# Attention stacks of 72 rows at a pitch of nine in place of 96 rows at a pitch of twelve, without the zero fills

## The chip, the cores and the metric

The kernel runs on one core of one Trainium2 chip. The metric is the device time of one execution in microseconds, taken as the median of the runs. The program is written by hand: every engine has its own instruction stream, and semaphores order the streams among each other.

## The reference

The reference takes two sequences of 512 tokens with 128 features through two layers. Each layer has an attention over a context of 154 tokens (16 heads of 8 features), and a feed-forward part with a mixture of experts; the first layer also has a causal self-attention of the 512 tokens. What matters here is the score product of each of the three attentions. In the first it is

```python
att = jnp.einsum('bhsd,bhtd->bhst', q, k) / jnp.sqrt(jnp.float32(d))   # d = 8
att = jnp.where(pad_mask == 0, jnp.float32(-1000000000.0), att)
att = jnp.where(subsq_mask == 0, jnp.float32(-1000000000.0), att)
prob = jax.nn.softmax(att, axis=-1)
out = jnp.einsum('bhst,bhtd->bhsd', prob, v)
```

and the two others have the same shape of product, with d = 8 as well.

## The kernel before, in words

**Stacks.** A score is a sum over only 8 features, so most rows of TensorE's array would be idle. The kernel uses them for precision: queries and keys are f32 numbers, each of which is split into three bf16 parts (high, middle, low). The nine products of a query part with a key part are laid over each other as rows of one contraction. For each head, `QA` (queries) and `KS` or `K1` (keys) hold a stack: product number `at` (0 to 8) of feature d lies in row `at + PITCH * d`. With `STACK = 96` and eight features `PITCH` is 12, so that rows 0 to 8 of each group of twelve are used and rows 9 to 11 hold zeros. Three more rows behind the stack (`STACK` to `TOP`) hold the three parts of the negated row maximum on the query side and ones on the key side, which subtracts the maximum within the product.

**From projection to stack** (`stack_dmas`, lines 385 to 401). A projection lies in PSUM with the features and heads over 128 partitions. ScalarE copies it to `f32T` (L700, L711) and casts the high part (`hi_part`, L660). VectorE makes the two other parts (`split`: L1261, L1262, L1263). Then SyncE issues nine transfers per stack from `parts` to the stack: three of the high part behind `hi_ready`, and six behind `split_ready`. One transfer writes 8 rows (one for each feature), each with 16 heads times 512 (or 308) bf16.

**Attention.** An item is four heads of one sequence. For each head, `s_job` (L922) multiplies rows 0 to STACK of the stacks for the maxima alone, VectorE reduces them (L1270), the maxima are split, transposed (L932), copied (L692) and sent by a transfer (L548, `QA<-nrows`) into the rows behind the stack. `t_job` (L953) then forms the transposed scores with rows 0 to TOP, ScalarE takes the exponential (L684), and `pass_v` (L976) multiplies by the values. The order of these jobs is fixed by slots written out by hand.

**Start.** SyncE first loads the inputs (L478 to L485), then issues the nine transfers of the context keys' stack (`SP_K0`), the nine of the first sequence's queries (`SP_Q0[0]`), four that write ones behind the key stacks (L496), and the nine of the second sequence's queries (`SP_Q0[1]`); then the first `QA<-nrows`. VectorE meanwhile normalises X (`normalise`, L1251), splits, casts the identity (L1514), takes the statistics of the second sequence (L1241, L1244), makes the masks (L1518 to L1525), and splits again.

**Fills.** GpSimd writes constants: it zeroes rows 0 to 95 of all the stacks (`zero_rows`, L569), sets ones in `V0`, `V1`, `VS` and `tail`, and zeroes `w_tail` and `tail`. Some of SyncE's transfers wait for these fills by `pool_fills`.

```python
STACK = 96
TOP = STACK + 3
PITCH = STACK // HD
```

Of the kernel before, what the change touches and what calls it, by code (L numbers as in the profile page):

```python
# [36 lines left out]
F32 = mybir.dt.float32  # L37
# [7 lines left out]
B, S, D = 2, 512, 128  # L45
H, HD = 16, 8
# [6 lines left out]
TB = S // P  # L53
QUADS = H // 4
ITEMS = B * QUADS
STACK = 96
TOP = STACK + 3
PITCH = STACK // HD
NEG = -float(2 ** 100)
# [126 lines left out]
def run_all(work):  # L186
    for _ in work:
        pass


def build(nc, early, late, consts, vecs, bs1, ws2, b2, bs2, bv, rscale, pad_mask, sub_mask, x, out):
    with ExitStack() as ctx:
        def sb(name, shape, dt=F32):
            return ctx.enter_context(nc.sbuf_tensor(name, shape, dt))

        def sem(name):
            return ctx.enter_context(nc.semaphore(name))
# [30 lines left out]
        QA = sb("QA", [P, B * H * S], BF16)  # L228
        KS = sb("KS", [P, B * H * S], BF16)
# [27 lines left out]
        K0_AT, K0_N = H * S, H * B * SC  # L257
        K0 = KS[:, K0_AT:K0_AT + K0_N].rearrange("p (h s) -> p h s", h=H)
        K1f = K1[:, :, :].rearrange("p h s -> p (h s)")
# [30 lines left out]
        def tiles(b):  # L290

            return slice(TB * b, TB * b + TB)
# [13 lines left out]
        pool_fills = sem("pool_fills")  # L306
# [78 lines left out]
        def stack_dmas(e, k, which):  # L385

            if k == SP_K0:
                dst, src, q_side = lambda at: K0[at:STACK:PITCH, :, :], lambda i: parts[:, k % 4, i, 0:B * SC], False
            elif k == SP_K1:
                dst, src, q_side = lambda at: K1[at:STACK:PITCH, :, :], lambda i: parts[0:KV * HD, k % 4, i, 0:B * SC], False  # L390
            else:
                q_side = k < SP_SELF or k >= SP_Q1 or k % 2 == 0
                b = SP_Q0.index(k) if k < SP_SELF else k - SP_Q1 if k >= SP_Q1 else (k - SP_SELF) // 2
                stack = QAv if q_side else KSv
                dst, src = lambda at: stack[at:STACK:PITCH, b, :, :], lambda i: parts[:, k % 4, i, :]
            for part in which:
# [72 lines left out]
        TAIL_BANK, GT_BANK = 5, 7  # L469


        FILL_K0, FILL_QA0, FILL_QA1, FILL_V, FILL_K1, FILL_KS0, FILL_KS1, FILL_W_TAIL, FILL_TAIL, FILL_VS, FILL_ALL = range(1, 12)


        @block.sync
        def _(sp):
            x_v = x.rearrange("b (t p) d -> b p t d", p=P)
            sp.dma_start(X[:, tiles(0), :], x_v[0]).then_inc(in_x[0], 16)  # L478
            sp.dma_start(we[:, :], early).then_inc(in_early, 16)
            sp.dma_start(vec[:, :], vecs).then_inc(in_vec, 16)  # L480
            sp.dma_start(cst[:, :], consts).then_inc(in_const, 16)
            sp.dma_start(sub_i, sub_mask.rearrange("(t p) k -> p t k", p=P)).then_inc(in_mask, 16)
            sp.dma_start(pad_i, pad_mask.partition_broadcast(P)).then_inc(in_mask, 16)
            sp.dma_start(X[:, tiles(1), :], x_v[1]).then_inc(in_x[1], 16)
            sp.dma_start(bv_b[:, :], bv.partition_broadcast(P)).then_inc(in_bv, 16)  # L485

            sp.wait_ge(pool_fills, FILL_K0)
            stack_dmas(sp, SP_K0, range(3))
            sp.wait_ge(pool_fills, FILL_QA0)
            stack_dmas(sp, SP_Q0[0], range(3))  # L490

            sp.wait_ge(ones_ready, 1)
            rest = (B * H * S - K0_AT - K0_N) // 8
            for stack, n, w in ((KS[STACK:TOP, K0_AT:K0_AT + K0_N], H, B * SC), (KS[STACK:TOP, 0:K0_AT], H, S),
                                (KS[STACK:TOP, K0_AT + K0_N:], 8, rest), (K1f[STACK:TOP, :], KV, B * SC)):
                sp.dma_start(stack.rearrange("p (a w) -> p a w", w=w),  # L496
                             ones_b[STACK:TOP, 0:w].unsqueeze(1).to_broadcast([3, n, w])).then_inc(stack_fill, 16)
            sp.wait_ge(pool_fills, FILL_QA1)
            stack_dmas(sp, SP_Q0[1], range(3))

            def keys1():
                yield
                sp.wait_ge(pool_fills, FILL_K1)
                for part in range(3):
                    stack_dmas(sp, SP_K1, (part,))
                    yield

            def load_weights():

                for piece in range(LATE_PIECES):  # L510
                    lo, hi = (N_LATE * (piece + i) // LATE_PIECES for i in range(2))
                    sp.dma_start(wl[:, lo:hi], late[:, lo:hi]).then_inc(in_late, 16)
                    for _ in range(4):
                        yield
                sp.wait_ge(pool_fills, FILL_W_TAIL)
                sp.dma_start(w_tail[0:HE, :], ws2).then_inc(in_tail, 16)
                sp.dma_start(w_tail[HE:HE + E1, :], b2).then_inc(in_tail, 16)
                sp.dma_start(w_tail[96:97, :], bs2).then_inc(in_tail, 16)
                sp.dma_start(bs1_c[:, :], bs1).then_inc(in_tail, 16)
                sp.dma_start(rs_b[:, :], rscale.partition_broadcast(P)).then_inc(in_tail, 16)  # L520
                yield

            def prep_self(b):
                for _ in range(8):
                    yield
                sp.wait_ge(pool_fills, FILL_KS1)
                stack_dmas(sp, SP_SELF + 2 * b, (0,))
                yield
                stack_dmas(sp, SP_SELF + 2 * b, (1, 2))
                stack_dmas(sp, SP_SELF + 2 * b + 1, (0,))  # L530
                yield
                stack_dmas(sp, SP_SELF + 2 * b + 1, (1, 2))
                yield

            def prep_cross1(b):
                for _ in range(5):
                    yield
                stack_dmas(sp, SP_Q1 + b, range(3))
                yield

            def attention_slot(slot):

                if slot not in MAX_IN:
                    return
                N = MAX_IN[slot]
                _, b, g = place(N)
                sp.wait_ge(nrows_ready, N + 1)
                sp.dma_start(QAv[STACK:TOP, b, 4 * g:4 * g + 4, :].rearrange("p h (t c) -> p (h t) c", c=P),  # L548
                             nrows[:, N % 2, :]).then_inc(max_rows[N % 2], 16)

            run_slots(FIRST_SLOTS, attention_slot, [(START_KEYS1, keys1()), (START_WEIGHTS, load_weights()), (START_SELF[0], prep_self(0)),
                                              (START_SELF[1], prep_self(1))])
            run_all(prep_cross1(0))
            for slot in LAST_SLOTS[:TB]:
                attention_slot(slot)
            run_slots(LAST_SLOTS[TB:], attention_slot, [(START_CROSS1, prep_cross1(1))])
            out_v = out.rearrange("b (t p) d -> b p t d", p=P)
            for b in range(B):
                sp.wait_ge(x_final, b + 1)
                sp.dma_start(out_v[b], X[:, tiles(b), :]).then_inc(written, 16)  # L560
            sp.wait_ge(written, 16 * B)


        @block.gpsimd
        def _(pool):
            fills = [0]

            def fill(view, value, last=True):
                ins = nc.gpsimd.memset(view, value)  # L569
                if last:  # L570
                    fills[0] += 1
                    ins.then_inc(pool_fills, 1)

            def zero_rows(stack):

                fill(stack.bitcast(F32), 0.0)

            zero_rows(KS[0:STACK, K0_AT:K0_AT + K0_N])
            zero_rows(QA[0:STACK, 0:H * S])
            zero_rows(QA[0:STACK, H * S:])  # L580
            pool.wait_ge(pool_fills, fills[0])
            pool.wait_ge(pool_fills, fills[0])
            fill(V0[:, :, :, :, HD], 1.0, last=False)
            fill(V1[:, :, :, :, HD], 1.0)
            pool.wait_ge(pool_fills, fills[0])
            zero_rows(K1f[0:STACK, :])
            pool.wait_ge(pool_fills, fills[0])
            zero_rows(KS[0:STACK, 0:K0_AT])
            zero_rows(KS[0:STACK, K0_AT + K0_N:])
            pool.wait_ge(pool_fills, fills[0])  # L590
            fill(w_tail[:, :], 0.0)
            pool.wait_ge(pool_fills, fills[0])
            fill(tail[64:P, :], 0.0)
            pool.wait_ge(pool_fills, fills[0])
            fill(VS[:, :, :, HD], 1.0)
            pool.wait_ge(pool_fills, fills[0])
            fill(tail[96:97, :], 1.0)
            for b in range(B):

                pool.wait_ge(wo_used, b + 1)  # L600
                nc.gpsimd.tensor_tensor(X[:, tiles(b), :], X[:, tiles(b), :], Y[:, tiles(b), :], ALU.add)\
                    .then_inc(base_ready, 1)
# [1040 lines left out]
```

## Time and profile before

| | us |
|---|---|
| runs | 414.04, 414.5, 418.12 |
| median | 414.5 |
| the profiled execution | 417.97 |
| its span | 416.2 |

The span is the time from the first to the last instruction that the profile shows; the rest of the execution's 417.97 us lies around it. The times in all the rows below come from this one execution, which was 3.47 us longer than the median. Start times are counted from the span's start. A busy share is that of an engine's own row, and engines overlap: of five shares none says by itself what the end waits for. The chain of waits is followed back from the last instruction, and each piece is what released the next one.

### The profile page before, as it was taken

What the parts mean: (1) busy time and instruction counts of PE and PEld (TensorE: products, weight loads), DVE (VectorE), ACT (ScalarE), POOL (GpSimd) and SP (SyncE); (2) the same over time, 40 slices, a digit from 0 to 9 for tenths busy, and PEclk for the clock granted to TensorE, in tenths of its full rate; (3) what the DMA queues carried; (4) which work ended last, traced back from release to release, by engine and by line L of the source; (5) the groups of instructions that cost most, each with busy time, mean ns of one, the idle gap of its engine ahead of it and who ended that gap; (6) DMA issues with size and microseconds to landing.
All of it is one profiled execution on the core that took longest, in us unless ns stands there. A gap on an engine that the chain in (4) does not pass through costs nothing.

```text
span 416.2 us, 6144 instructions
## 1 busy us (share of the span) xinstructions
PE 341.9 (82%) x2244; PEld 179.5 (43%) x2244; DVE 231.5 (56%) x708; ACT 216.4 (52%) x447; POOL 19.7 (5%) x18
## 2 busy tenths in 40 slices
PE   2576999978717979599988885998877999899796
PEld 0344555543203444244454323473463343433464
DVE  6967556661407679277776303055286666861651
ACT  2241666678601586266656728418504677676531
POOL 9700000000000000000010001000000000000000
PEclk9975999999955699699999999999995589999789
DMA  6333233000430004200000000000300300000000
GB/s 209 94 101 110 74 103 100 5 4 1 128 101 0 1 19 141 74 4 1 3 2 4 2 2 0 0 2 0 113 2 3 115 4 2 3 4 0 0 27 25
DMA packets 17031, 16.42 MB, mean 39 GB/s; under 512 B 2557, under 2 KB 16234, under 8 KB 17002
## 3 DMA queue, kind: packets, MB, share of 16 engines
q1 hardware_dynamic: 17002, 16.04, 12.7%
q8 instruction: 18, 0.29, 0.3%
q14 instruction: 11, 0.09, 0.1%
HBM read 4.78 MB, written 0.52 MB: 13 GB/s over the span
## 4 chain that ended last, share of the span: by engine, by line
PE 57%; DVE 16%; ACT 10%; DMA 7%; SPq 5%; issue 4%; ACTq 0%; DVEq 0%
PE PS L976 11%; PE PS L953 10%; PE PS L922 6%; SPq L401 5%; DVE nmax L1270 4%; PE PS L1102 4%; DMA QA<-nrows 4%; PE PS L1120 3%; PE PS L955 3%; PE PS L986 3%; PE PS L1098 2%; ACT PR L684 2%; PE PS L1174 2%; DVE Y L1251 2%; PE PS L883 2%
## 5 line engine op out<-in xcount | busy, mean ns | idle before, releaser
L1270 DVE TENSOR_REDUCE nmax<-PS 128x2 f32<-128x308 f32 (+4 forms) x256 | 113.3, 479 | 78.2 <-PE PS L926 39.4
L684 ACT ACTIVATE PR<-PS 96x512 f32<-96x512 f32 (+4 forms) x256 | 122.2, 513 | 57.7 <-PE PS L957 32.2
L922 PE MATMUL PS<-KS,QA 96*128 96x154 bf16 (+4 forms) x256 | 66.8, 291 | 16.9 <-issue 10.3
L953 PE MATMUL PS<-QA,KS 99*128 99x512 bf16 (+1 forms) x192 | 64.0, 337 | 14.5 <-DMA QA<-nrows 9.0
L922 PEld LDWEIGHTS PS<-KS,QA 96*128 96x128 bf16 x256 | 26.5, 105 | 53.2 <-DVE nmax L1270 23.8
L976 PE MATMUL PS<-PR,V 96*9 96x512 f32 x256 | 36.0, 637 | 0.6 <-ACT PR L684 0.6
L953 PEld LDWEIGHTS PS<-QA,KS 99*128 99x128 bf16 (+1 forms) x192 | 20.8, 108 | 32.7 <-ACT PR L684 14.4
L926 PE MATMUL PS<-causal_b,ident_b 128*128 128x128 bf16 x128 | 30.5, 239 | 0.0
L674 ACT ACTIVATE O<-PS 128x512 f32<-128x512 f32 x24 | 14.2, 594 | 28.7 <-PE PS L976 28.4
L953 PE MATMUL PS<-QA,K 99*96 99x512 bf16 x64 | 28.1, 457 | 1.2 <-ACT PR L684 1.2
L957 PE MATMUL PS<-causal_tb,ident_b 128*128 128x128 bf16 x128 | 28.2, 222 | 0.0
L1292 DVE RECIPROCAL rden<-PS 128x16 f32<-128x16 f32 x24 | 6.2, 257 | 34.3 <-PE PS L986 34.0
L976 PE MATMUL PS<-PR,VS 128*9 128x512 f32 (+3 forms) x256 | 24.1, 449 | 1.4 <-ACT O L674 1.4
L955 PE MATMUL PS<-msk_t,ident_b 96*96 96x512 bf16 x64 | 25.1, 392 | 0.0
L816 ACT ACTIVATE PR<-PS 128x512 f32<-128x512 f32 x26 | 15.0, 598 | 19.3 <-PE PS L1098 9.7
L924 PE MATMUL PS<-msk,ident_b 128*128 128x154 bf16 x128 | 24.9, 244 | 0.0
L922 PE MATMUL PS<-K,QA 96*128 96x154 bf16 x128 | 21.6, 263 | 4.0 <-issue 1.4
L1472 DVE SCALAR_TENSOR_TENSOR X<-PS,G,X 128x96 f32<-128x96 f32 x32 | 10.2, 318 | 19.9 <-PE PS L1120 19.0
L922 PEld LDWEIGHTS PS<-K,QA 96*128 96x128 bf16 x128 | 12.5, 112 | 18.2 <-issue 7.3
L692 ACT ACTIVATE nrows<-PS 48x128 bf16<-48x128 bf16 x24 | 6.4, 266 | 24.7 <-PE PS L932 24.7
L1098 PE MATMUL PS<-yT,wl 128*128 128x512 f32 x36 | 17.6, 608 | 1.9 <-ACT PR L816 1.9
L1102 PE MATMUL PS<-PR,wl 128*128 128x512 f32 x40 | 18.5, 597 | 0.5 <-ACT PR L816 0.5
(162 smaller groups left out, 462.3 us busy)
## 6 DMA issues: line engine op xcount, KB each, us to landing
QA<-parts SPq DMA_DIRECT2D x54, 128.0 KB
wl<-in_late SPq DMA_DIRECT2D x4, 665.5 KB, 4.1
KS<-parts SPq DMA_DIRECT2D x18, 128.0 KB
KS<-parts SPq DMA_DIRECT2D x9, 77.0 KB
cst<-in_consts SPq DMA_DIRECT2D x1, 552.0 KB, 6.3
X<-in_x SPq DMA_DIRECT2D x2, 256.0 KB, 5.0
out_x<-X SPq DMA_DIRECT2D x2, 256.0 KB, 2.3
QA<-nrows SPq DMA_DIRECT2D x24, 12.0 KB
```

Source lines behind the costliest of these rows:

```text
L401: e.dma_start(dst(at), src(part)).then_inc((stacked if part < 2 else stacked3)[k], 16)
L684: nc.scalar.activation(PRv[0:rows, N % 2, hh, at:at + S - q0], bank(T_BANKS[tj % 2], rows, S - q0, q0), ACT.Exp).then_inc(probs, 1)
L922: last = mm(bank(bk, P, w, w * i), q, keys, start=True, stop=layer == CROSS1)
L924: last = mm(bank(bk, P, w, w * i), ident_b[:, :], msk[:, b, t, :], start=False, stop=True)
L926: last = mm(bank(bk, P, P, P * t), ident_b[:, :], causal_b[:, :], start=False, stop=True)
L953: last = mm(bank(bk, rows, S - q0, q0), keys, QAv[0:TOP, b, h, q0:S], start=True, stop=layer == CROSS1)
L955: last = mm(bank(bk, rows), ident_b[0:KT, 0:KT], msk_t[:, b, S * j:S * j + S], start=False, stop=True)
L957: last = mm(bank(bk, rows, P, q0), ident_b[:, :], causal_tb[:, :], start=False, stop=True)
L976: last = mm(PS[32 * head:32 * head + HD + 1, PV_BANK, q0:S], v, PRv[0:rows, N % 2, head, at:at + S - q0], start=j == 0, stop=j == len(jobs ...
L1098: last = mm(bank(bk), W(w, chunks[0]), yT[:, tokens(b)], start=True, stop=True)
L1102: last = mm(bank(bk), W(w, chunks[i]), HB[:, s, :], start=i == 0, stop=i == len(srcs) - 1)
L1270: nc.vector.tensor_reduce(nmax[:, N % 2, at:at + len(ts)], PS[:, S_BANKS[sj % 3], 0:w * len(ts)].rearrange("p (t k) -> p t k", k=w), AX.X, ...
```

## The change

`STACK` becomes 72, which is nine rows for each of eight features. `PITCH` follows as 9 and `TOP` as 75. The zero rows between the products are gone, so that every row of a stack is written by a transfer, and the six fills of the stacks are left out, with the waits of SyncE for them. The other fills keep their order, with new numbers.

```diff
-STACK = 96
+STACK = 9 * HD
 TOP = STACK + 3
 PITCH = STACK // HD
...
-        FILL_K0, FILL_QA0, FILL_QA1, FILL_V, FILL_K1, FILL_KS0, FILL_KS1, FILL_W_TAIL, FILL_TAIL, FILL_VS, FILL_ALL = range(1, 12)
+        FILL_V, FILL_W_TAIL, FILL_TAIL, FILL_VS, FILL_ALL = range(1, 6)
...
-            sp.wait_ge(pool_fills, FILL_K0)
             stack_dmas(sp, SP_K0, range(3))
-            sp.wait_ge(pool_fills, FILL_QA0)
             stack_dmas(sp, SP_Q0[0], range(3))
...
-            sp.wait_ge(pool_fills, FILL_QA1)
             stack_dmas(sp, SP_Q0[1], range(3))
...
-                sp.wait_ge(pool_fills, FILL_K1)
                 for part in range(3):
                     stack_dmas(sp, SP_K1, (part,))
                     yield
...
-                sp.wait_ge(pool_fills, FILL_KS1)
                 stack_dmas(sp, SP_SELF + 2 * b, (0,))
...
-            def zero_rows(stack):
-
-                fill(stack.bitcast(F32), 0.0)
-
-            zero_rows(KS[0:STACK, K0_AT:K0_AT + K0_N])
-            zero_rows(QA[0:STACK, 0:H * S])
-            zero_rows(QA[0:STACK, H * S:])
-            pool.wait_ge(pool_fills, fills[0])
-            pool.wait_ge(pool_fills, fills[0])
             fill(V0[:, :, :, :, HD], 1.0, last=False)
             fill(V1[:, :, :, :, HD], 1.0)
-            pool.wait_ge(pool_fills, fills[0])
-            zero_rows(K1f[0:STACK, :])
-            pool.wait_ge(pool_fills, fills[0])
-            zero_rows(KS[0:STACK, 0:K0_AT])
-            zero_rows(KS[0:STACK, K0_AT + K0_N:])
             pool.wait_ge(pool_fills, fills[0])
             fill(w_tail[:, :], 0.0)
```

GpSimd's stream at the program's start, before (names are the filled tiles, behind them partitions and elements; `L1636` are the constants that every program sets):

```order
L1636 MEMSET const-uint8-127 128x1
L564 UNCONDITIONAL_BRANCH [waits barrier_Pool_Activation_PE_DVE_SP_gather]
L569 MEMSET KS 96x2464
L569 MEMSET QA 96x4096 x2
L569 MEMSET V 96x64 [waits pool_fills]
L569 MEMSET V 96x16
L569 MEMSET K 96x616 [waits pool_fills]
L569 MEMSET KS 96x4096 [waits pool_fills]
L569 MEMSET KS 96x1632
L569 MEMSET w_tail 128x128 [waits pool_fills]
L569 MEMSET tail 64x512 [waits pool_fills]
```

and in the changed kernel:

```order
L1617 MEMSET const-uint8-127 128x1
L559 UNCONDITIONAL_BRANCH [waits barrier_Pool_Activation_PE_DVE_SP_gather]
L564 MEMSET V 96x64
L564 MEMSET V 96x16
L564 MEMSET w_tail 128x128 [waits pool_fills]
L564 MEMSET tail 64x512 [waits pool_fills]
```

The six fills of `KS`, `QA` and `K` are gone, and the small ones follow the constants at once.

SyncE's stream of the first stacks in the changed kernel, to be read against the same transfers of before, of which the first of each stack had `pool_fills` among its waits:

```order
L401 DMA KS<-parts 8x16x308 [waits hi_ready]
L401 DMA KS<-parts 8x16x308 x2
L401 DMA KS<-parts 8x16x308 [waits split_ready]
L401 DMA KS<-parts 8x16x308 x2
L401 DMA QA<-parts 8x16x512 [waits hi_ready]
L401 DMA QA<-parts 8x16x512 x2
L494 DMA KS<-ones_b 3x16x308 [waits ones_ready]
L494 DMA KS<-ones_b 3x16x512
L543 DMA QA<-nrows 3x16x128 [waits nrows_ready]
```

Number, order and size of the transfers are those of before; what is new in them are the rows of the stacks that they write.

## Rows read from the trace of the kernel before

**Rows 1.** Page, busy time of the engines.

```profile
PE 341.9 (82%) x2244; PEld 179.5 (43%) x2244; DVE 231.5 (56%) x708; ACT 216.4 (52%) x447; POOL 19.7 (5%) x18
```

**Rows 2.** Chain that ended last: start us, us, what; the start, then at 114 us.

```profile
3.91 0.88 DVE stats L1241 x4
...
15.13 1.27 DVE PR L1518
...
17.47 0.70 DVE res L1261
...
19.38 0.61 SPq L401
...
22.65 3.48 DMA QA<-parts
...
34.90 3.29 DMA QA<-nrows
...
114.71 5.65 DMA KS<-parts
```

**Rows 3.** Timeline to 26 us: start us, us, engine line op out<-in xcount.

```profile
2.83 7.11 POOL L569 MEMSET QA<- 96x4096 f32 x2
...
4.82 0.38 DVE L1244 BATCH_NORM_AGGREGATE mv<-stats 128x2 f32<-128x6 f32 x4
...
5.89 4.20 DVE L1251 TENSOR_SCALAR Y<-X,mv,sm 128x128 f32<-128x128 f32 x4 [0.69 <-ACT sm L628]
...
10.23 1.09 PE L883 MATMUL PS<-cst,Y 128*128 128x128 f32 x4 [2.80 <-DVE Y L1251]
...
11.02 5.04 POOL L569 MEMSET KS<- 96x4096 f32 x2
...
11.57 3.10 DVE L1514 CAST ident_b<-cst 128x128 bf16<-128x128 f32 x1
...
14.90 0.63 ACT L660 ACTIVATE parts<-f32T 128x512 bf16<-128x512 f32 x1
...
19.27 1.11 DVE L1251 TENSOR_SCALAR Y<-X,mv,sm 128x128 f32<-128x128 f32 x4
...
24.10 1.85 PE L1206 MATMUL PS<-ident_b,msk 128*96 128x128 bf16 x16
```

**Rows 4.** Longest fill by form: line engine op, xcount | busy us, mean ns.

```profile
L569 POOL MEMSET KS<- 96x4096 f32 x1 | 3.6, 3567 | 0.1
```

**Rows 5.** Timeline of SyncE's queue: start of issuing, us for all of them.

```profile
2.25 0.43 SPq L481 DMA_DIRECT2D cst<-in_consts  x1
...
3.75 0.43 SPq L484 DMA_DIRECT2D X<-in_x  x1
...
7.40 2.14 SPq L401 DMA_DIRECT2D KS<-parts  x3
...
15.65 7.62 SPq L401 DMA_DIRECT2D QA<-parts  x9
...
28.35 6.50 SPq L401 DMA_DIRECT2D QA<-parts  x9
```

**Rows 6.** Transfers issued by 8 us: KB each, median us from issue to landing.

```profile
cst<-in_consts SPq DMA_DIRECT2D x1, 552.0 KB, 6.3
X<-in_x SPq DMA_DIRECT2D x1, 256.0 KB, 7.0
```

**Rows 7.** Stretches: us, busy of PE, PEld, DVE, ACT, POOL; PEclk, DMA share, GB/s.

```profile
117.50:120.50 3.00, 0.00 (x0) 0.00 (x0) 0.00 (x0) 0.00 (x0) 0.00 (x0) 0.50 0.52 156
120.50:123.00 2.50, 0.00 (x0) 0.00 (x0) 0.00 (x0) 0.00 (x0) 0.00 (x0) 0.50 0.08 25
163.00:167.90 4.90, 3.96 (x46) 2.17 (x43) 4.13 (x13) 3.52 (x10) 0.00 (x0) 1.00 0.55 177
```

**Rows 8.** Matmuls by form: rows*columns of the weights, xcount | busy us, mean ns.

```profile
L924 PE MATMUL PS<-msk,ident_b 128*128 128x154 bf16 x128 | 24.9, 244 | 0.0
L922 PE MATMUL PS<-KS,QA 96*128 96x154 bf16 x128 | 24.9, 244 | 2.1 <-DVE nmax L1270 1.7 <-DMA QA<-parts 0.3
```

## The prediction

> **What bounds the kernel now.** I read the page's busy shares first. TensorE is busy 82% of the span, VectorE 56%, ScalarE 52% and GpSimd 5% [rows 1]: GpSimd's work is small, so its fills can matter only by what they hold up. The chain of waits tells where. At the start it runs through the statistics, VectorE's normalisation and masks, the split of the first queries, and six issues of SyncE, then through the landing of `QA<-parts` and of `QA<-nrows` [rows 2]. TensorE has no long work before 26.1 us, and its first `t_job` comes at 38.2 (34.90 + 3.29). Later the chain is mostly TensorE's, but for the self-attention's stacks, where it ends in a transfer: the last piece of issuing, at 114.71, is followed by 5.65 us until `KS<-parts` [rows 2], and no engine works from 117.5 to 120.5 [rows 7]. The change touches both places: the fills lie in the start, the pitch in all the stack transfers.
>
> **Matmuls over 72 or 75 rows.** Only the contraction gets shorter, and the counts and columns stay. With 154 columns, 128 rows and 96 rows both take a mean of 244 ns [rows 8]. 72 lies outside these two, by as much as they lie apart. I take no change; the ends are the gain if TensorE's time went by rows, which equal means exclude, and nothing. Cost: 0.
>
> **The fills on GpSimd.** Of its 19.7 us, the two fills of `QA` (7.11 us from 2.83), those of `KS` (5.04 us from 11.02) and two smaller ones go. None is in the chain, and SyncE's waits on them cost about nothing, for the stack's high part is ready at 7.40 or later [rows 5]. What counts is VectorE beside them. The same four `L1251` take 4.20 us from 5.89, and 1.11 us from 19.27; the first group ends at 10.09, right behind the end of the `QA` fills (9.94) [rows 3]. `L1514`, a cast of 128 columns, takes 3.10 us; it starts 0.55 us behind a `KS` fill of 3567 ns [rows 3, 4], and ends at 14.67, right behind its end (11.02 + 3.57 = 14.59). So VectorE is held there twice: by 4.20 - 1.11 = 3.1 us, and by 3.10 - 0.28 = 2.8 us, if the cast of one 128x128 tile costs what one free `L1251` of such a tile does (1.11 / 4). That is 5.9 us off VectorE. The fills that stay have at most 512 columns; at the rate of the long one (3567 ns for 4096) that is 0.45 us each, five or six of them, so they are over by some 4 us, ahead of the first `L1251`. How much of the 5.9 us arrives:
>
> - `Y` is ready at 5.89 + 1.11 = 7.0 instead of 10.09. But TensorE's transposes (`L883`) read the identity, which lands with `cst` at 2.25 + 6.3 = 8.55 [rows 5, 6]. They start at 8.6 instead of 10.23: 1.6 us earlier. Projection and ScalarE's casts follow at the same distance, so the high part of the queries is ready at 14.90 + 0.63 - 1.6 = 13.9.
> - SyncE: three transfers of the context keys from 7.40 to 9.54 [rows 5]; their split took 11.57 - 10.09 = 1.5 us with what little lies ahead of it, so it is done by 8.9. Six more follow at once. Six issues take 3.9 us: in the chain the first starts at 19.38, the sixth at 22.65 (0.65 us apart), and each is 0.61 us [rows 2]. That is until 13.5. The queries' first three go out from 13.9 to 15.9 (before from 15.65).
> - VectorE: the second half of X lands at 3.75 + 7.0 = 10.75 [rows 5, 6], and this is the new wait that eats most of the gain. The cast is over by then, and the statistics take 0.88 + 0.38 us [rows 2, 3], with the gaps between them 1.3: 12.05. The masks take 17.47 - 15.13 = 2.34 [rows 2]: 14.4. The split of the queries takes 19.38 - 17.47 = 1.9: 16.3 instead of 19.38, **3.1 us earlier**.
> - SyncE's other six start at 16.3, and the three before are out at 15.9. If VectorE were free of charge they could start at 15.9, so SyncE bounds the gain from above, at 3.5 us.
> - The other things that the first `s_job` waits for keep up: VectorE's second `L1251` (19.27 before) follows the split and the transposes of the mask (`L1206`, over at 25.95 before, 0.2 us ahead of the landing at 26.13) come from it by the same path, so they move by 3.1 too.
>
> **What follows the start.** Behind the queries SyncE issues the ones, the second sequence's stack (from 28.35) and the first `QA<-nrows` at 34.90. The middle of this waits for VectorE's split behind six reductions, which follow the first `s_job`; the part from 28.35 to 34.90 is 6.50 us of issues and waits [rows 5]. All of it moves by the same time. No later stage waits for anything that is tied to the clock on the wall, so the shift reaches the end.
>
> **The transfers at pitch nine.** Their number (90 of `L401`, nine for each of ten stacks), sizes and the 8 rows of each stay. Their time is seen where they are back to back: a share of 0.52 of 16 engines at 156 GB/s is 0.52 x 16 x 1024 / 156 = 54.6 ns for a packet of 1 KB, and 0.55 at 177 GB/s is 50.9 ns [rows 7]. The share of a little over one half says that about eight engines work, so one transfer (128 packets) takes 16 x 51 to 16 x 55 = 0.81 to 0.87 us, more than the 0.65 us between issues: a backlog grows behind a long row of issues, which is the 5.65 us landing [rows 2]. Because the queries' three and six now follow with 0.4 us between them rather than 1.8, the six find a backlog; 3 x 0.85 less the 1.96 in which they are issued is 0.6 us, and I take 0.1 to 0.3 of it as visible. The new rows: the bounds are 50.9 and 54.6 ns, and I take the time per packet as unchanged. The trace speaks for the low engine count and not for a place of the rows.
>
> The Trainium skill (SBUF — State Buffer, section "Door 1: The DMA port swizzle") speaks against this change: it states that partitions 0 to 63 reach only eight of the sixteen ports, no more than 0 to 31 do. By it the stacks of before spread their rows 0 to 95 over more ports than rows 0 to 71. The trace of before shows transfers at one pitch alone, so it neither agrees nor disagrees.
>
> **Sum.** 3.1 us earlier, less 0.1 for the backlog, is 3.0 us: 417.97 - 3.0 = 415.0 for the profiled execution. That one lies 3.47 us above the median, which I take as disturbance that has nothing to do with the start, so 414.5 - 3.0 = **411.5 us**, 0.7% less. A measurement of this kernel tells about 1% (4.1 us) from no change.
>
> **Rivals.**
>
> *The shorter stacks make transfers collide (slower).* Of the 8 rows of a transfer, 5 or 6 lay below row 64 (0, 12, 24, 36, 48, 60 of the first), and now 7 or all 8 do (0, 9, ... 63). If the way into the lower rows is what limits them, a packet goes from about 52 to 52 x 8 / 6 = 69 ns at the worst. The chain sees some 51 transfers back to back: 9 and 9 at the start less what is hidden, 18 and 9 in the self-attention, and some of the last stage. Per nanosecond that is 51 x 16 = 0.82 us. So 17 ns cost 13.9 us, and the time is 411.5 + 13.9 = 425.4. It eats the whole gain from 3.0 / 0.82 = 3.7 ns per packet on, and the time is over 1% slower from 8.8 ns. For it speaks that the transfers are at the engines' limit, against it that eight engines at 51 ns move only 177 GB/s. Chance 0.13; about three quarters of it over 1%.
>
> *The new rows even the engines out (faster).* From 120.5 to 123.0 TensorE waits while the share is 0.08, which is little more than one engine of sixteen [rows 7]: a straggler. If the straggler comes from where its rows lie, the new places can save up to these 2.5 us: 409.0, over 1% faster. Chance 0.17.
>
> *The fills hold nobody up (no change).* VectorE's long `L1251` also lies beside the input loads, of which `cst` and X come in until 8.55 and 10.75. Then the holds stay, and the time is 414.5. Against it: the long cast comes when the loads have landed, and both end with a fill. Chance 0.10.
>
> *The forecast*, 410 to 413 us: chance 0.60.
>
> **Range and chances.** 408.5 to 415.5 holds the forecast, the case of no change and most of the evened one, and leaves out the collision beyond about 1 us of loss. Faster by over 1% (below 410.4) is the evened case, and 0.09 of the forecast, where SyncE's bound of 3.5 us meets a little luck: 0.26. Slower by over 1% is 0.09. The rest, 0.65, is within 1%.
>
> **What would show it.** `L1251` at 1.1 us and `L1514` below 0.3 us show the holds gone; the six issues of `QA<-parts` starting near 16.3 show the chain; the first `s_job` near 23.1 and the first `t_job` near 35.2 show the arrival. The packet time and the share behind the last `KS<-parts` decide between the two rivals on the transfers. The forecast is wrong if the first `t_job` is early and the end is not: then the place to look is the wait ahead of the first self-attention product, which before lasts to 123 us [rows 7].

## The result and the profile after

The changed kernel takes **453.28 us** (median of 451.62, 453.0, 453.57 and 460.41) where the kernel before takes 415.16. The ratio is **1.088**, with a 95% interval from 1.082 to 1.094: 9% slower, where 0.7% faster was forecast, and outside the range. Medians, here and below, count all runs, but ratios leave out every run over 1.5% above the fastest of its kernel, and the profiled execution is such a one (460.41 us, span 458.6, mean granted clock 0.787 against 0.802 to 0.851 in the other three), so the sizes that it shows are some 2% too large.

The page's busy times and the row of TensorE's granted clock in tenths of full speed (9 is 0.9 or more), over 40 slices of 11.5 us:

```profile
PE 390.6 (85%) x2244; PEld 201.0 (44%) x2244; DVE 227.5 (50%) x708; ACT 219.4 (48%) x447; POOL 4.6 (1%) x12
...
PEclk9855555999965699799999999999855555556779
```

GpSimd is down from 19.7 to 4.6 us [rows 1], VectorE and ScalarE are where they were, and TensorE has the same 2244 matmuls but 48.7 us more. The row of the clock tells why: the granted clock is at 0.5 of full speed (1.2 instead of 2.4 GHz) in two long stretches, slices 3 to 7 and 30 to 36. They lie in the two cross attentions. The page of before has there only short dips, at the head of each:

```profile
PEclk9975999999955699699999999999995589999789
```

The start, in the timeline of the changed kernel (start us, us, engine line op, out<-in, count):

```profile
5.94 1.11 DVE L1232 TENSOR_SCALAR Y<-X,mv,sm 128x128 f32<-128x128 f32 x4 [0.69 <-ACT sm L609]
...
7.75 1.12 PE L864 MATMUL PS<-cst,Y 128*128 128x128 f32 x4 [0.19 <-DMA cst<-in_consts]
...
8.74 0.22 DVE L1495 CAST ident_b<-cst 128x128 bf16<-128x128 f32 x1
...
10.22 0.87 DVE L1222 BATCH_NORM_STATS2 stats<-X 128x6 f32<-128x128 f32 x4 [1.26 <-DMA X<-in_x]
...
23.31 0.23 PE L903 MATMUL PS<-KS,QA 72*128 72x154 bf16 x1 [2.21 <-DMA QA<-parts]
```

and in its chain of waits (start us, us, what):

```profile
18.86 4.32 DMA QA<-parts
...
32.30 3.02 DMA QA<-nrows
...
130.06 5.05 DMA KS<-parts
135.11 2.46 issue
```

The start came as early as forecast. The normalisation takes 1.11 instead of 4.20 us, the cast 0.22 instead of 3.10 [rows 3]; VectorE then waits for the second half of X; the first product is at 23.31, and `QA<-nrows` lands at 35.3 instead of 38.2 [rows 2].

The same stretches of both kernels side by side (us, busy of PE, PEld, DVE, ACT, POOL, then PEclk, DMA share, GB/s). Before: the ramp (from the first product for the maxima until the attention runs evenly), the main part of the cross attention of layer 0, and that of layer 1:

```profile
26.20:44.00 17.80, 12.56 (x88) 8.59 (x89) 12.80 (x36) 4.89 (x9) 0.00 (x0) 0.71 0.27 79
44.00:86.00 42.00, 41.00 (x335) 22.59 (x334) 25.97 (x82) 27.53 (x51) 0.00 (x0) 1.00 0.24 70
330.00:385.00 55.00, 51.67 (x330) 22.30 (x329) 30.95 (x104) 39.11 (x77) 0.00 (x0) 0.94 0.03 8
```

and after, with a stretch of transfers alone as the last line:

```profile
23.30:42.00 18.70, 14.56 (x88) 10.49 (x89) 13.33 (x36) 2.95 (x7) 0.00 (x0) 0.53 0.26 75
42.00:101.00 59.00, 58.02 (x333) 30.34 (x332) 25.73 (x80) 27.15 (x50) 0.00 (x0) 0.69 0.17 50
346.00:427.00 81.00, 79.15 (x328) 32.51 (x327) 32.38 (x105) 41.97 (x76) 0.00 (x0) 0.54 0.01 4
133.00:135.00 2.00, 0.00 (x0) 0.00 (x0) 0.00 (x0) 0.00 (x0) 0.00 (x0) 0.50 0.54 171
```

The account closes. The start gives 2.9 us (26.2 to 23.3). The ramp costs 0.9 (17.8 to 18.7), the first cross attention 17.0 (42.0 to 59.0), the second 26.0 (55.0 to 81.0), and all the stages between them and behind them 1 us together: 42.0 of the 42.4 us between the two spans. In both stages the counts of instructions are the same within a few, VectorE and ScalarE have nearly the same work in them, and TensorE is busy almost from end to end. What has changed is the granted clock, from 1.00 to 0.69 and from 0.94 to 0.54.

### The profile page after: what moved, and what is told of

It reads as the page before. It is cut to its first block, busy times and chain, and to the rows that moved or that the text cites. A ratio compares the mean times of both kernels' runs of the same rounds, so it can differ in the third digit from the quotient of the medians.

```text
span 458.6 us, 6131 instructions
## 1 busy us (share of the span) xinstructions
PE 390.6 (85%) x2244; PEld 201.0 (44%) x2244; DVE 227.5 (50%) x708; ACT 219.4 (48%) x447; POOL 4.6 (1%) x12
## 3 DMA queue, kind: packets, MB, share of 16 engines
q1 hardware_dynamic: 17002, 16.04, 11.5%
## 4 chain that ended last, share of the span: by engine, by line
PE 65%; DVE 9%; ACT 8%; SPq 6%; DMA 6%; issue 4%; ACTq 0%; DVEq 0%
PE PS L957 13%; PE PS L934 12%; PE PS L903 8%; SPq L401 6%; PE PS L1083 4%; PE PS L936 3%; DMA QA<-nrows 3%; PE PS L967 3%; DVE nmax L1251 3%; PE PS L1101 2%; PE PS L1079 2%; PE PS L905 2%; PE PS L1155 2%; PE PS L864 2%; PE PS L874 2%
## 5 line engine op out<-in xcount | busy, mean ns | idle before, releaser
L903 PE MATMUL PS<-KS,QA 72*128 72x154 bf16 (+4 forms) x256 | 72.6, 313 | 17.3 <-issue 9.3
L934 PE MATMUL PS<-QA,KS 75*128 75x512 bf16 (+1 forms) x192 | 69.3, 365 | 14.4 <-DMA QA<-nrows 8.9
L903 PEld LDWEIGHTS PS<-KS,QA 72*128 72x128 bf16 x256 | 29.2, 115 | 56.9 <-issue 29.4
L957 PE MATMUL PS<-PR,V 96*9 96x512 f32 x256 | 50.5, 874 | 0.3 <-ACT PR L665 0.3
L934 PE MATMUL PS<-QA,K 75*96 75x512 bf16 x64 | 39.5, 639 | 0.5 <-ACT PR L665 0.5
L934 PEld LDWEIGHTS PS<-QA,KS 75*128 75x128 bf16 (+1 forms) x192 | 22.5, 117 | 32.6 <-ACT PR L665 14.5
L905 PE MATMUL PS<-msk,ident_b 128*128 128x154 bf16 x128 | 30.7, 289 | 0.0
L903 PE MATMUL PS<-K,QA 72*128 72x154 bf16 x128 | 26.6, 313 | 3.9 <-issue 1.4
L903 PEld LDWEIGHTS PS<-K,QA 72*128 72x128 bf16 x128 | 15.2, 133 | 24.6 <-issue 19.4
L967 PE MATMUL PS<-cst,O 128*128 128x128 f32 x96 | 19.2, 337 | 1.4 <-ACT O L655 1.4
L1453 DVE SCALAR_TENSOR_TENSOR X<-PS,G,X 128x96 f32<-128x96 f32 x32 | 10.2, 318 | 19.9 <-PE PS L1101 19.0
```

The source lines that it names most:

```text
L903: last = mm(bank(bk, P, w, w * i), q, keys, start=True, stop=layer == CROSS1)
L905: last = mm(bank(bk, P, w, w * i), ident_b[:, :], msk[:, b, t, :], start=False, stop=True)
L934: last = mm(bank(bk, rows, S - q0, q0), keys, QAv[0:TOP, b, h, q0:S], start=True, stop=layer == CROSS1)
L957: last = mm(PS[32 * head:32 * head + HD + 1, PV_BANK, q0:S], v, PRv[0:rows, N % 2, head, at:at + S - q0], start=j == 0, stop=j == len(jobs ...
L967: last = tr(bank(bk, P, P, P * t), O[:, N % 2, P * t:P * t + P], ident)
```

## The experiments

All are compared with the kernel before, run on the same chip in the same rounds (its medians there were 416.4 us for experiments 1 to 4, 418.0 for 5 to 7, 418.1 for 8, 9 and 11, and 417.1 for 10 and 12). In what follows, s stands for the rows over which the products for the maxima contract (`s_job`), t for those of the transposed scores (`t_job`). Before has s 96 and t 99, the change s 72 and t 75.

**1. The rows without the missing fills.** The kernel before, with the one line

```diff
-STACK = 96
+STACK = 9 * HD
```

> The kernel before with STACK = 72 alone; GpSimd's fills stay, over rows 0 to 71, and hold VectorE at the start as before. Rows theory (TensorE is granted its lower clock through the two cross attentions because their score products contract over 72 and 75 rows instead of 96 and 99): granted clock near 0.80, two cross stages some 17 and 26 us longer than before, and no early start, so 3 us more than the changed kernel: 452 to 458 us. Early-start theory (the 3 us that the missing fills give shift the work against whatever grants the clock, or leave it cold at a bad moment): the start is as before, so 414 to 416 us, clock 0.90. Transfer theory (collisions of the stack transfers at pitch nine): the transfers' packets take clearly over 55 ns and the loss lies ahead of the first products of each stage.

Measured: 449.8 us, ratio 1.081 (1.070 to 1.092). The profiled run, of 442.99 us, has

```profile
PEclk9995559999975599799999999999975555699889
```

and its first products come where they did before (26.27 us). So the early start is not needed for the loss, and neither are the missing fills. The theory that fewer rows lower the clock stands, with less than the 17 and 26 us that it gave for the two stages: this run's span is 25.0 us longer than that of before (441.2 against 416.2).

**2. The place of the products without fewer rows.** Products nine apart in rows 0 to 71, zeros up to row 95, maxima in 96 to 98:

```diff
-PITCH = STACK // HD
+DATA = 9 * HD
+PITCH = DATA // HD
...
-                dst, src, q_side = lambda at: K0[at:STACK:PITCH, :, :], lambda i: parts[:, k % 4, i, 0:B * SC], False
+                dst, src, q_side = lambda at: K0[at:DATA:PITCH, :, :], lambda i: parts[:, k % 4, i, 0:B * SC], False
```

> Products nine apart in rows 0 to 71 as in the change, but rows 72 to 95 are kept as zeros, the maxima stay in rows 96 to 98, and the score products contract over 96 and 99 rows as before; fills as before. Rows theory (the number of rows named by the instruction counts, whatever is in them): clock near 0.90, 414 to 416 us. Data theory (only rows or cells with something other than zero count; before had zeros in 24 of 96 rows too, so it differs from the changed kernel in nothing then): it does not tell the two kernels apart and could not explain the result, but if the interleaving of zeros with data matters, 450 us or more. Transfer theory (the rows that the transfers write are those of the change): slow, 445 us or more.

Measured: 415.6 us, ratio 1.0005 (0.997 to 1.004), clock 0.90. The nine transfers of each stack write exactly the rows that the changed kernel's write (only the maxima and the ones lie elsewhere), and cost nothing. In the changed kernel itself a packet in the stretch with transfers alone takes 0.54 x 16 x 1024 / 171 = 51.7 ns (last row above), within the 50.9 to 54.6 of before [rows 7]. The theory that the transfers collide is out.

**3. The early start without fewer rows.** Each fill of a stack in pieces of 256 columns:

```diff
-                fill(stack.bitcast(F32), 0.0)
+                words = stack.bitcast(F32)
+                n = words.shape[-1]
+                for lo in range(0, n, 256):
+                    fill(words[:, lo:min(lo + 256, n)], 0.0, last=lo + 256 >= n)
```

> The kernel before, with each zero fill cut into fills of 256 f32 columns (0.2 us each). 96 and 99 rows stay. VectorE should be held at most by one short fill at a time. Rows theory: the start is 2 to 3 us earlier, the clock stays near 0.90, 411 to 413 us. Early-start theory: the start is early as in the changed kernel, so the clock falls to near 0.80 and the time is 450 us or more. If VectorE is held until GpSimd has no fill left at all, the start is that of before and the time is 415 us.

Measured: 414.1 us, ratio 0.994 (0.991 to 0.998). The timeline:

```profile
3.14 8.94 POOL L569 MEMSET QA<- 96x256 f32 x32
...
5.68 1.12 DVE L1254 TENSOR_SCALAR Y<-X,mv,sm 128x128 f32<-128x128 f32 x4 [0.69 <-ACT sm L631]
```

GpSimd fills from 3.1 to 12.1 us without a pause, and the normalisation in the middle of it takes 1.12 us. So VectorE waits for the fill that is running, not for GpSimd to be done, and a long fill is what makes the hold long. That agrees with the Trainium skill (SBUF — State Buffer, section "Who interferes with whom"): a VectorE instruction in a two-port mode and a GpSimd instruction exclude each other for one whole instruction. The first product is at 24.4 us, 1.9 us early, and the clock stays up (0.90). An early start does no harm.

**4. Only the products for the maxima over fewer rows** (s 72, t 99). As experiment 2, with

```diff
-                    q = QAv[0:STACK, b, h, P * t:P * t + P]
+                    q = QAv[0:DATA, b, h, P * t:P * t + P]
```

and the same for the keys.

> As the kernel with nine apart and zeros up to row 95, but the products for the maxima (s_job) contract over 72 rows, and only the transposed scores (t_job) over 99. Rows theory in the form that every row of a product counts: between the two, some of the 42 us lost, 420 to 445 us, by how many products with fewer rows there are (s_job has 154 columns, t_job 512). Rows theory in the form that only whole quarters of 32 rows count (72 and 96 are both three quarters, 75 and 99 are three and four): 414 to 416 us, as before.

Measured: 422.0 us, ratio 1.013 (1.007 to 1.019). By the total alone that would be some of the loss. The stretches of the profiled run (421.34 us) say otherwise:

```profile
0.00:29.20 29.20, 13.63 (x50) 8.41 (x51) 19.47 (x53) 9.66 (x17) 17.05 (x16) 1.00 0.47 136
...
47.00:89.00 42.00, 41.02 (x335) 22.59 (x333) 25.82 (x81) 27.42 (x52) 0.00 (x0) 1.00 0.24 70
...
333.00:388.00 55.00, 51.60 (x332) 22.20 (x329) 30.90 (x104) 38.73 (x76) 0.00 (x0) 0.94 0.03 9
```

The two cross stages take 42 and 55 us at clocks of 1.00 and 0.94, to the digit what they take before. In this run the extra time lies ahead of the first product, at 29.1 instead of 26.3 us, and there the timeline shows

```profile
10.87 5.08 POOL L570 MEMSET KS<- 96x4096 f32 x2
...
10.98 3.57 DVE L1263 CAST parts<-res 128x308 bf16<-128x308 f32 x1
```

The cast of the keys' split, 0.52 us in the profile of before, was caught by the long fill of `KS` a moment before the identity's cast would have been. So the hold is partly a draw: which instruction it meets depends on tenths of a microsecond, and it is dearer where SyncE waits for the result. The profiled run of experiment 9, with the same fills, shows the same cast at 3.57 us and its first product at 28.6. Two more runs of this kernel are as long (421.55 and 422.45); that theirs has the same cause is likely but was not seen, as one run was profiled. The fourth took 431.86 us at a mean clock of 0.86 instead of 0.90, so that this kernel always keeps its clock is not shown.

**5. The transposed scores over three rows less** (s 96, t 96). As experiment 2, with

```diff
-                last = mm(bank(bk, rows, S - q0, q0), keys, QAv[0:TOP, b, h, q0:S], start=True, stop=layer == CROSS1)
+                last = mm(bank(bk, rows, S - q0, q0), keys, QAv[0:STACK, b, h, q0:S], start=True, stop=layer == CROSS1)
```

> As the kernel with products nine apart and zeros up to row 95 (415.6 us, both products for the maxima over 96 rows), but the transposed scores contract over rows 0 to 95 instead of 0 to 98. The three rows of the maxima are left out of the computation, so the output is that of a softmax without its maximum subtracted; nothing else changes, and all waits stay. Quarter theory (what counts is how many quarters of 32 rows a product reaches: 99 reaches four, 96 and 75 three): the two cross stages run at the lower clock, 440 to 455 us, though only three rows are gone. Row theory (each row counts alike): three of 99 rows are 1/8 of the way from 99 to 75, so at most a few us, 414 to 420 us. Data theory (what is in the rows counts): rows 96 to 98 held three rows of data that are now gone, while the rows of products are the same, so also 414 to 420 us, unless these three rows carry much.

The kernel leaves out the subtraction of the maximum.

Measured: 418.4 us, ratio 1.001 (0.996 to 1.006), clock 0.92. Its clock row is

```profile
PEclk9966899999965599799999999999996899999889
```

Whole quarters of the array are not what counts: 96 rows reach only three, and lose nothing.

**6. The transposed scores over all 128 rows** (s 96, t 128). Before, with fills over 128 partitions and

```diff
-                    keys = K0[0:TOP, h, SC * b + CT[j]:SC * b + CT[j] + KT]
+                    keys = K0[0:P, h, SC * b + CT[j]:SC * b + CT[j] + KT]
```

> The kernel before with zeros up to row 127 and the transposed scores over all 128 rows instead of 99 (fills over 128 partitions, same number of columns; the ones go out behind the fills, which are over by then). Quarter theory: 99 rows already reach the fourth quarter, so the clock and the time are those of before, 414 to 416 us. Row theory: 29 more rows are more activity, so the clock may come up sooner in the stretches where before is still at its lower level (the 10 us from 33 us on, and at the start of the other stages): 408 to 414 us.

Measured: 415.3 us, ratio 0.994 (0.990 to 0.998), just faster than before, whose median in these rounds is 418.0. Its clock row is

```profile
PEclk9996899999966599799999999999996899999889
```

In the second cross attention (slices 31 to 33) it comes up sooner than before's `558`. But experiment 5, with fewer rows than before, has the same `689` there and gained nothing. So the gain is measured, and that it comes from the clock or from the added rows is not shown.

**7. The changed kernel with 24 rows of zeros behind its stacks** (s 72, t 99 in the cross attentions), written by three transfers from ScalarE's queue:

```diff
+            for stack, n, w in ((KS[TOP:WIDE, K0_AT:K0_AT + K0_N], H, B * SC), (QA[TOP:WIDE, :], B * H, S), (K1f[TOP:WIDE, :], KV, B * SC)):
+                act.dma_start(stack.rearrange("p (a w) -> p a w", w=w),
+                              zeros_b[TOP:WIDE, 0:w].unsqueeze(1).to_broadcast([WIDE - TOP, n, w])).then_inc(zero_fill, 16)
```

> The changed kernel (72 rows, maxima in rows 72 to 74, no fills of the stacks), with rows 75 to 98 of the queries and of the two context key stacks set to zero by three transfers from ScalarE's queue behind the masks, and the transposed scores of the two cross attentions over 99 rows; the self attention stays at 75. The fourth quarter of the array sees only zeros. Quarter theory by the rows that an instruction names: clock near 0.90 in both cross stages, the early start stays, 411 to 414 us. Data theory (rows of zeros are no activity): the cross stages stay at the lower clock, 448 us or more. If the three transfers collide with the second stack of the queries, the first transposed score comes 1 to 2 us later than in the changed kernel.

Measured: 425.5 us, ratio 1.020 (1.012 to 1.027). The clock is back and the time is not. The clock row, a stretch of the first cross attention, and SyncE's queue:

```profile
PEclk9999999999995599889999999999996679999889
...
42.00:86.00 44.00, 41.01 (x301) 22.92 (x305) 21.74 (x63) 24.94 (x45) 0.00 (x0) 1.00 0.23 69
```

```profile
24.83 13.91 SPq L404 DMA_DIRECT2D QA<-parts  x9
38.79 0.77 SPq L546 DMA_DIRECT2D QA<-nrows  x1
```

Nine transfers that took 6.50 us to issue in the kernel before [rows 5], and 7.10 in the changed one, take 13.91 beside the zeros' packets. The first transposed score comes at 45.0 us, 6.8 us later than before and 9.7 later than in the changed kernel, where 1 to 2 were expected. The span is 7.0 us longer than that of before, so this delay is the whole loss.

**8 and 9. Rows of zeros alone.** As experiment 5 with 75 and with 84 in place of 96 rows. All three kernels have the same stacks, in which rows 72 to 95 are zeros, and leave the same three rows out: from 96 over 84 to 75 only rows of zeros are dropped.

> As the kernel whose transposed scores contract over rows 0 to 95 (418.4 us, no slower than before), with one number changed: 0 to 74. Stacks, fills, transfers, waits and the start are the same, the maxima are left out of the computation here too. Row-count theory (the rows that the transposed scores name decide the clock in the two cross stages): the lower clock holds there as in the changed kernel, 440 to 460 us. If it is instead the maxima's place, the missing zeros or the missing fills, 415 to 420 us.

> The same with 0 to 83. Row-count theory: the loss begins somewhere between 75 and 96 rows; a gradual effect gives a time between those of 75 and 96 rows (425 to 440 us), a step gives one of the two (418 or over 440 us). The clock's stretches show which.

Both kernels, too, leave out the subtraction of the maximum.

Measured: 440.3 us with 75 rows, ratio 1.050 (1.037 to 1.064); 420.0 us with 84 rows, ratio 1.005 (1.000 to 1.010). The clock of the 75:

```profile
PEclk9885559999976599699999899999955555786779
```

With nothing but the number in the instruction changed, the changed kernel's picture is there. This profiled run of 75 rows is a longer one (451.6 us); its other two took 434.3 and 440.3, at a mean clock of 0.86, so they show the same loss, less of it.

84 rows lose next to nothing in most of their ten runs (417.2 to 433.5 us), but the profiled one is the longest:

```profile
PEclk9996899999955899799999999999965589757789
```

Here the first cross attention keeps its clock and the second loses part of it: the transposed scores there take 70.8 us from the first to the last, against 60.8 before. So 84 rows are a border case, in which the clock is lost in some executions.

**10. Both products** (s 72, t 84), as experiment 9 with the products for the maxima over rows 0 to 71:

> The kernel with the transposed scores over rows 0 to 83 (420.0 us with the maxima's products over 96 rows; maxima left out), with one more edit: the maxima's products over 72 rows. If rows of both products count together, the lower clock holds for longer in the cross stages: 428 to 445 us. If only the transposed scores' rows count, 420 us as there.

Measured: 445.4 us, ratio 1.067 (1.059 to 1.076).

```profile
PEclk9885559999985598799999999999976555699879
```

Fewer rows in the maxima's products cost no clock beside 99 rows of the others (the profiled run of experiment 4), and 25 us beside 84. The rows of both count, together.

**11. Sixteen rows of zeros in four transfers**, at an earlier place in ScalarE's queue (s 72, t 91): as experiment 7 with `WIDE = TOP + 16`, and the transfers for the first sequence ahead of the second's projection.

> The changed kernel with 16 rows (75 to 90) behind its stacks set to zero by four transfers from ScalarE's queue, two behind the cast of the first queries and two behind the masks, and the transposed scores of the cross attentions over 91 rows; the self attention stays at 75. If 91 rows are enough for the higher clock and the smaller transfers do not hold up the second stack of queries (24 rows did: the first transposed score came at 42 us), the early start stays and the time is 411 to 413 us. If 91 rows are not enough, 430 us or more. If the transfers still collide, 415 to 420 us.

Measured: 441.3 us, ratio 1.051 (1.041 to 1.060). Both ways of failing at once: the nine transfers of the first queries' stack, beside which the zeros now go, take 13.44 us, and the clock is lost in the second cross attention. (The first transposed score of experiment 7 came at 45.0 us, not at 42 as the expectation has it.)

```profile
PEclk9865799999955799699999999999966555799789
```

```profile
13.45 13.44 SPq L404 DMA_DIRECT2D QA<-parts  x9
```

**12. The two small gains together.** The kernel before with fills in pieces of 512 columns over 128 partitions, and the transposed scores over 128 rows.

> The kernel before with two edits that each gained 0.6%: the zero fills cut into pieces (512 f32 columns), which frees VectorE at the start, and the transposed scores over 128 rows. If the two gains are separate (2 to 3 us of start, and a higher clock or a steadier one in the later stages), 410 to 412 us, 1.2% below before. If the gain of 128 rows was only steadiness of the start, 412 to 414 us.

Measured: **412.0 us**, ratio 0.989 (0.984 to 0.994), faster than both kernels. Its chain has the first stack's landing at 24.34 instead of 26.13 us:

```profile
19.01 5.33 DMA QA<-parts
24.48 0.29 PE PS L926
```

The two gains add up (0.6% each, 1.1% together). That of the short fills is explained by the start; that of the 128 rows stays open, as in experiment 6.

## Why the prediction was wrong, point by point

- **"Matmuls over 72 or 75 rows ... Cost: 0"** is the step that failed. Two forms with 128 and 96 rows and the same 244 ns [rows 8] answered how long a product takes at a given clock. That was taken to say that rows cost nothing at all, and the bound ("the gain if TensorE's time went by rows, which equal means exclude, and nothing") had no losing side. Both means are of one stage of one kernel and mix both clocks alike, so they could not show a cost of this kind. What the runs showed in its place: the 64 transposed scores of the second cross attention have the same columns and take 639 ns on average instead of 457 (before, then after):

```profile
L953 PE MATMUL PS<-QA,K 99*96 99x512 bf16 x64 | 28.1, 457 | 1.2 <-ACT PR L684 1.2
L934 PE MATMUL PS<-QA,K 75*96 75x512 bf16 x64 | 39.5, 639 | 0.5 <-ACT PR L665 0.5
```

  The cause is how TensorE's clock is granted, as experiments 8 to 10 show: it falls to or stays at 1.2 GHz in the cross attentions when the products name few rows. The term that was put at 0 is 17 and 26 us in the profiled run.
- **"No later stage waits for anything that is tied to the clock on the wall, so the shift reaches the end"** was true of waits. It read the later stages as fixed in length, while the row of the clock in the page of before had dips at the head of both cross attentions. Each dip was a place where the stage could also have stayed down.
- **The fills** were right in kind: two holds, 3.1 and 2.9 us (4.20 to 1.11, 3.10 to 0.22), and little of it arriving because X's second half lands late (at 10.2, against 10.75 foreseen). There was a third hold, which the prediction counted as the mask's own work: `L1518` ends 0.35 us behind the last long fill of `KS` (16.41 and 16.06 us), and takes 0.45 us without it. Before, then after:

```profile
15.05 1.36 DVE L1518 TENSOR_SCALAR PR<-PR 128x616 f32<-128x616 int32 x1
...
11.42 0.45 DVE L1499 TENSOR_SCALAR PR<-PR 128x616 f32<-128x616 int32 x1
```

  The transposes were earlier than worked out (7.75 for 8.6), because `cst` landed 5.5 us after its issue instead of 6.3.
- **3.0 us at the first product and the first transposed score** came out (23.31 against 23.1, and 35.3 against 35.2), but by luck, as two errors cancelled. The split is done at 15.0 us, not 16.3, so that SyncE's nine issues (5.91 us from 13.57) follow without a gap, and SyncE, not VectorE, sets the time: the last is issued 3.8 us early (18.86 for 22.65), past the bound of 3.5. And it lands after 4.32 us instead of 3.48, 0.8 us more, where the backlog was put at 0.1.
- **The transfers at pitch nine unchanged** was right (51.7 ns; experiment 2): no cost of the port rule that the prediction quotes from the Trainium skill (SBUF — State Buffer, section "Door 1: The DMA port swizzle") shows here. Why it does not was not tested.
- **The rivals.** The slower one named the wrong mechanism, so its 425.4 us says nothing. That the stragglers even out is not shown: behind the last issue there are 5.05 + 2.46 us, against 5.65 + 2.74 in the chain of before, which is 0.9 less of the 2.5, but the same landing takes 3.95 us in experiment 2 and 6.19 in experiment 1, both at a pitch of nine. A rival on the granted clock was missing, though the profile has a row for it.

What the Trainium skill says of the gate (TensorE: Matmul & The Clock Gate, Part 1) is that it follows how busy the engine has been recently. Busy in the sense of the share of time does not tell the two kernels apart here: 58.02 of 59.00 us and 79.15 of 81.00 us were busy, at 0.69 and 0.54, and before 41.00 of 42.00 us and 51.67 of 55.00, at 1.00 and 0.94.

## What to carry to other kernels

Before a change to the shape of products, look at the clock row for the stages that run them, and treat a stage which needs some time at its head to reach the higher clock as one that may not reach it: price it at both levels. Rows of the contraction that cost no time at a given clock are not free to drop, even when they hold zeros. Adding such rows gave the clock back in experiment 7, but writing them delayed the attention by 7 us; price that too. An engine with 5% of busy time may hold another for microseconds by the length of one instruction; cutting that instruction into pieces frees the other without removing the work.

## What the runs showed of the hardware

- Rows of zeros count for the granted clock as rows. With stacks and data the same, 96, 84 and 75 rows gave 418.4, 420.0 and 440.3 us, and with s 72 instead of 96 the 84 rows gave 445.4. In the profiled runs, one for each, s 96 with t 96 and s 72 with t 99 kept the clock of before in both cross attentions, s 96 with t 84 and s 72 with t 91 lost it in the second alone, and s 96 with t 75 and s 72 with t 84 or 75 lost it in both.
- How strongly each row counts, and why the clock stays down in one execution for longer than in the next (442.99 to 463.45 us for the same kernel in experiment 1), is open. So is what is counted: the runs varied the rows that instructions name, never the array's inner work.
- The self-attention kept its clock in all kernels. It has the same rows in its products in the changed kernel, and a mask product over 128 rows beside each. That alone does not explain it: the first cross attention, which lost its clock, has mask products as well, over 128 rows beside those for the maxima and over 96 beside the transposed scores, and the second has none. The reason was not tested.
- Transfers of zeros by a broadcast about doubled the time in which nine stack transfers could be issued: from 5.9 us in the changed kernel to 13.4 (16 rows, the first queries) and from 7.1 to 13.9 (24 rows, the second).
